# Paged attention in a two-layer kernel: page numbers loaded a batch ahead, new values behind their own keys, weight parts spread over a chunk, the output in its own buffer

### Which function is being tuned?

```python
q = jnp.einsum('bsd,ed->bse', x, Wq).reshape(64, 32, 32, 128)       # k, v: 8 heads
q = _rope(_rmsnorm(q, q_norm_w), pos);  k = _rope(_rmsnorm(k, k_norm_w), pos)
kc = k_cache[block_table].reshape(64, 512, 8, 128)                  # 16 pages of 32 keys; vc likewise
k_all = jnp.concatenate([kc, k], axis=1);  v_all = jnp.concatenate([vc, v], axis=1)
scores = jnp.where(valid, jnp.einsum('bqhd,bkhd->bhqk', q, k_all) * SCALE, -1e30)
o = jnp.einsum('bhqk,bkhd->bqhd', jax.nn.softmax(scores, axis=-1), v_all)
x2 = jnp.einsum('bse,de->bsd', o, Wo)
routing = jax.nn.softmax(x2 @ gate_w.T)
x = x + (x2 * (routing @ in_channel_scale) @ sign(weight).T) * (routing @ out_channel_scale) + bias
```

### What was edited?

The page numbers of a batch are loaded to registers behind the keys of the batch before, and the new values of a batch are begun behind its own keys. The first batch's pages and value gathers are put among the last key tiles of the projections. The four parts of a chunk's weights are made one every four tiles. In the output stage the result gets a buffer of its own, GpSimd adds the bias to the residual input ahead, VectorE adds the rest, and the last tile has steps cut in four. The diff, cut to its core:

```diff
         # projections, SyncE
-            for w in range(2):
-                chunk(NQ + w, w, keys)
+            chunk(NQ, 0, keys)
             sp.load(pages, d["table"].rearrange("(o n) -> o n", o=1)[:, 0:NPP])
-            for k in range(NPP):
+            def first_page(k):
                 page = sp.snap(pages[k], min_val=0, max_val=PAGES - 1)
                 sp.dma_start(t["kst0"][:, k, :, :].rearrange("p h n -> p (h n)"),
                              d["kT"][bass.ds(page, 1), :, :].rearrange("a p n -> (a p) n")).then_inc(t["k_in0"], 16)
+            g = NQ + 1
+            sp.wait_ge(wlo_ready, g * DC + DC)
+            load(g + 2, 1)
+            for tile in range(NT):
+                sp.wait_ge(stage_ready, g * NT + tile + 1)
+                keys(g, tile, tile % 2)
+                first_page(tile)
         # projections, GpSimd
-            with pool.Fori(1, NN // U) as turn:
+            CH = L // P
+            GATHER = 2 * CH
+            with pool.Fori(1, NN // U - GATHER) as turn:
                 for u in range(U):
                     body(turn, u)
-
-            for c in range(L // P):
+            for c in range(CH):
+                with pool.Fori(NN // U - GATHER + 2 * c, NN // U - GATHER + 2 * c + 2) as turn:
+                    for u in range(U):
+                        body(turn, u)
                 nc.gpsimd.indirect_dma_start(t["vst0"][:, c, :], None, d["v"],
                                              bass.IndirectOffsetOnAxis(t["vrows"][:, 0, c:c + 1], 0))\
         # projections, ScalarE: weights(g, w, turn, parts)
                 if started(turn):
                     act.wait_ge(proj_mm, (g - 1) * NT)
-                for c in range(DC):
-                    nc.scalar.activation(whi[w][:, c, :], wraw[w][:, c, :], ACT.Copy).then_inc(whi_ready, 1)
+                for c in parts:
+                    nc.scalar.activation(whi[w][:, bass.ds(c, 1), :], wraw[w][:, bass.ds(c, 1), :], ACT.Copy)\
+                        .then_inc(whi_ready, 1)
...
-                weights(g + 1, 1 - w, turn0 + w)
                 if peel:
+                    weights(g + 1, 1 - w, turn0 + w, [0])
                     for u in range(U):
                         norms(0, u)
                         if u >= 2:
                             copy_out(0, u)
                 with act.Fori(1 if peel else 0, NT // U) as k:
+                    weights(g + 1, 1 - w, turn0 + w, [k])
                     for u in range(U):
                         norms(g * (NT // U) + k, u)
                         copy_out(g * (NT // U) + k, u)
         # projections, VectorE: weights(g, w, parts) likewise
             def chunk(g, w, cos, sin, peel=False):
-                weights(g + 1, 1 - w)
                 if peel:
+                    weights(g + 1, 1 - w, [0])
                     for u in range(U):
                         norms(0, u, u, cos, sin)
                 with dve.Fori(1 if peel else 0, NT // U) as k:
+                    weights(g + 1, 1 - w, [k])
                     for u in range(U):
...
         # attention, SyncE
                 sp.dma_start(qst[i][:], d["qT"][bass.ds(b, 1), :, :].rearrange("a p n -> (a p) n")).then_inc(q_in[i], 16)
                 if not zero(b):
-
-                    sp.load(pages, d["table"].rearrange("(o n) -> o n", o=1)[:, bass.ds(b * NPP, NPP)])
...
+            def pages_of(g, j):
+                sp.load(pages, d["table"].rearrange("(o n) -> o n", o=1)[:, bass.ds((g * BT + j) * NPP, NPP)])
...
+            pages_of(0, 1)
             batch(0, 0, True)
-            batch(0, 1, True)
             sp.wait_ge(zeroed, 2)
             new_values(0, 0)
-            batch(0, 2)
-            new_values(0, 1)
-            batch(0, 3)
-            new_values(0, 2)
+            for j in range(1, BT):
+                batch(0, j, j < 2)
+                pages_of(0, j + 1)
+                new_values(0, j)
             with sp.Fori(1, NG - 1) as g:
                 for j in range(BT):
                     batch(g, j)
-                    new_values(g, j - 1)
+                    pages_of(g, j + 1)
+                    new_values(g, j)
             for j in range(BT):
                 batch(NG - 1, j)
-                new_values(NG - 1, j - 1)
+                if j < BT - 1:
+                    pages_of(NG - 1, j + 1)
+                new_values(NG - 1, j)
...
             load_heads(sp, d, 0, 0, t["raw0"], t["raw0_in"])
-            new_values(NG, -1)
         # output_ffn
+        fin = raw_scales[:, 0, :]
...
                 else:
                     sp.wait_ge(fin_ready, tile)
-                    sp.dma_start(d["out"][bass.ds((tile - 1) * P, P), :], att[:]).then_inc(fin_out, 16)
+                    sp.dma_start(d["out"][bass.ds((tile - 1) * P, P), :], fin).then_inc(fin_out, 16)
                 sp.dma_start(x1b[:], d["x1"][bass.ds(tile * P, P), :]).then_inc(x1_in, 16)
         # output_ffn, GpSimd
             def add(tile):
-                pool.wait_ge(scaled, tile + 1)
-                nc.gpsimd.tensor_tensor(att[:], att[:], bias1[:], ALU.add).then_inc(biased, 1)
-                pool.wait_ge(biased, tile + 1)
                 pool.wait_ge(x1_in, 16 * (tile + 1))
-                nc.gpsimd.tensor_tensor(att[:], att[:], x1b[:], ALU.add).then_inc(fin_ready, 1)
+                nc.gpsimd.tensor_tensor(x1b[:], x1b[:], bias1[:], ALU.add).then_inc(rest_ready, 1)
         # output_ffn, TensorE
+            def last_ffn():
+                tile = NT - 1
+                pe.wait_ge(att_ready, tile + 1)
+                pe.wait_ge(osc_ready, tile)
+                for c in range(DC):
+                    pe.transpose(psF[:, c * P:(c + 1) * P], att[:, c * P:(c + 1) * P], t["ident"][:]).then_inc(attT_mm, 1)
+                for c in range(DC):
+                    pe.wait_ge(attT_ready, tile + 1 + c)
+                    mm = pe.matmul(psZ[:, 0:NE], attT[:, c * P:(c + 1) * P], gate[:, c, :],
+                                   start=(c == 0), stop=(c == DC - 1))
+                mm.then_inc(logit_mm, 1)
+                pe.wait_ge(route_ready, tile + 1)
+                pe.transpose(psZ[0:KS, P:2 * P], route[:], t["ident"][:]).then_inc(routeT_mm, 1)
+                pe.wait_ge(routeT_ready, tile + 1)
+                for c in range(DC):
+                    mm = pe.matmul(psF[:, c * P:(c + 1) * P], scales[0:KS, 0, c * P:(c + 1) * P], routeT[0:KS, :],
+                                   start=True, stop=True)
+                mm.then_inc(in_mm, 1)
+                pe.matmul(psW[0][:], routeT[0:KS, :], scales[0:KS, 1, :], start=True, stop=True).then_inc(out_mm, 1)
+                for c in range(DC):
+                    pe.wait_ge(zlo_ready, tile + 1 + c)
+                    pe.matmul(psZ[:], zhi[:, c * P:(c + 1) * P], wb[:, c, :], start=(c == 0), stop=False)
+                    mm = pe.matmul(psZ[:], zlo[:, c * P:(c + 1) * P], wb[:, c, :], start=False, stop=(c == DC - 1))
+                mm.then_inc(ffn_mm, 1)
         # output_ffn, ScalarE
                     if not zero(tile):
-                        act.wait_ge(fin_out, 16 * tile)
+                        act.wait_ge(fin_ready, tile)
                     nc.scalar.activation(att[:], psW[u][:], ACT.Copy).then_inc(att_ready, 1)
...
+            for c in range(DC):
+                act.wait_ge(z_ready, tile + 1 + c)
+                nc.scalar.activation(zhi[:, c * P:(c + 1) * P], attT[:, c * P:(c + 1) * P], ACT.Copy).then_inc(zhi_ready, 1)
+            act.wait_ge(out_mm, tile + 1)
+            nc.scalar.activation(att[:], psW[0][:], ACT.Copy).then_inc(osc_ready, 1)
         # output_ffn, VectorE
                     dve.wait_ge(osc_ready, tile + 1)
                     nc.vector.tensor_tensor(att[:], psZ[:], att[:], ALU.mult).then_inc(scaled, 1)
+                    dve.wait_ge(scaled, tile + 1)
+                    dve.wait_ge(rest_ready, tile + 1)
+                    if not zero(tile):
+                        dve.wait_ge(fin_out, 16 * tile)
+                    nc.vector.tensor_tensor(fin, att[:], x1b[:], ALU.add).then_inc(fin_ready, 1)
...
+            tile = NT - 1
+            ffn(tile, 2)
+            lag = 2
+            for c in range(DC + lag):
+                if c < DC:
+                    part = slice(c * P, (c + 1) * P)
+                    dve.wait_ge(in_mm, tile + 1)
+                    nc.vector.tensor_tensor(attT[:, part], psF[:, part], attT[:, part], ALU.mult).then_inc(z_ready, 1)
+                if c >= lag:
+                    part = slice((c - lag) * P, (c - lag + 1) * P)
+                    dve.wait_ge(zhi_ready, tile + 1 + c - lag)
+                    nc.vector.tensor_tensor(zlo[:, part], attT[:, part], zhi[:, part].bitcast(F32), ALU.subtract)\
+                        .then_inc(zlo_ready, 1)
+            ffn(tile, 5)
```

More of the change, by code:

```diff
@@ L873, in _, with weights @@
         def _(act):
-            def weights(g, w, turn):
+            def weights(g, w, turn, parts):
                 act.wait_ge(w_in[w], 16 * (turn + 1))
```

(48 more changed lines are left out.)

### What did one profiled run look like?

One profiled execution on the slowest core, in us unless ns is written; L12 is line 12 of the kernel. 1 busy time (PEld: TensorE's weight loads), 2 busy tenths in 40 slices (PEclk: granted clock), 3 DMA queues, 4 the chain that ended last, 5 costly groups with the idle time before them and its releaser, 6 DMA issues. The chain is left out here.

```text
span 2601.5 us, 55001 instructions
## 1 busy us (share of the span) xinstructions
PE 2467.3 (95%) x15970; PEld 2203.0 (85%) x15970; DVE 1655.4 (64%) x4234; ACT 1558.7 (60%) x4377; POOL 770.8 (30%) x727
## 2 busy tenths in 40 slices
PE   6998999999989899999999999999999998999998
PEld 4787777878778799999999999999999886888886
DVE  6755555555530688888888888888888776333332
ACT  3324666666642677777877777777787765333331
POOL 5503777777750122212211222122122210101011
PEclk9999999999999899999999999999999998999999
DMA  3222333333342688888888888888888874323231
GB/s 114 85 70 70 96 96 111 96 94 97 110 136 105 213 276 261 282 281 277 273 284 274 271 267 285 277 275 280 277 277 273 279 266 181 106 97 105 97 105 36
DMA packets 367603, 484.83 MB, mean 186 GB/s; under 512 B 36608, under 2 KB 275456, under 8 KB 364848
## 3 DMA queue, kind: packets, MB, share of 16 engines
q1 hardware_dynamic: 311728, 315.66, 38.2%
q0 software_dynamic: 37376, 134.76, 15.0%
q10 hardware_dynamic: 18432, 33.56, 3.5%
HBM read 391.57 MB, written 92.27 MB: 186 GB/s over the span
## 5 line engine op out<-in xcount | busy, mean ns | idle before, releaser
L1230 PE MATMUL psO<-pT,vst 128*128 128x128 f32 x4096 | 542.5, 276 | 0.0
L1230 PEld LDWEIGHTS psO<-pT,vst 128*128 128x128 f32 x4096 | 499.4, 192 | 0.0
L1289 ACT ACTIVATE pT<-psTp 128x512 f32<-128x512 f32 x512 | 305.7, 597 | 259.2 <-PE psTp L1209 243.3
L1350 DVE TENSOR_TENSOR klo<-kst,khi 128x544 fp32r<-128x544 f32 x384 | 277.5, 723 | 190.4 <-PE psS L50 146.0
L1281 ACT ACTIVATE p_sb<-p_sb,negm 128x544 f32<-128x544 f32 x512 | 382.1, 746 | 19.5 <-DVE negm L1367 16.1
L1367 DVE CUSTOM_DVE_ANT_0 p_sb<-psS,mask 128x544 f32<-128x544 f32 x512 | 367.0, 717 | 0.0
L48 PE MATMUL psP<-whi,xThi 128*128 128x512 f32 x768 | 317.0, 413 | 11.8 <-ACT stage L930 8.0
L1209 PE MATMUL psTp<-ident,p_sb 128*128 128x128 f32 x2048 | 309.0, 273 | 0.0
L50 PE MATMUL psP<-whi,xTlo 128*128 128x512 f32 x768 | 303.3, 395 | 0.0
L49 PE MATMUL psP<-wlo,xThi 128*128 128x512 f32 x768 | 301.8, 393 | 0.0
L1158 POOL DMA_INDIRECT vst<-v_dram,rows x252 | 260.4, 1033 | 109.6 <-issue 60.8
(11 more groups left out here) (213 smaller groups left out, 4678.7 us busy)
## 6 DMA issues: line engine op xcount, KB each, us to landing
kst<-kT_dram SPq DMA_DIRECT2D x1024, 128.0 KB
qT_dram<-stage SPq DMA_DIRECT2D x128, 256.0 KB, 2.3
qst<-qT_dram SPq DMA_DIRECT2D x64, 512.0 KB, 7.1
oT_dram<-oT ACTq DMA_DIRECT2D x128, 256.0 KB, 4.1
raw<-oT_dram SPq DMA_DIRECT2D x32, 1024.0 KB, 6.4
wraw<-wqkv_dram SPq DMA_DIRECT2D x12, 1024.0 KB, 5.1
kTn_dram<-stage SPq DMA_DIRECT2D x32, 256.0 KB, 2.3
vn_dram<-stage SPq DMA_DIRECT2D x32, 256.0 KB, 2.0
```

The costliest lines, as they stand in the source:

```text
L1230: mm = pe.matmul(out[:, l % G4, :], vst[i][:, c, h * HD:(h + 1) * HD], pT[l % 4][:, c * P:(c + 1) * P], start=(l % G4 == 0 and c == 0), st ...
L1289: nc.scalar.activation(pT[l % 4][:], psT[l % 2][:], ACT.Copy).then_inc(pT_ready, 1)
L1350: nc.vector.tensor_tensor(klo[:, slot(l), :].rearrange("p (k n) -> p k n", n=PSIZE), kst[i][:, :, h, :], khi[:, slot(l), :].rearrange("p ( ...
```

### What were the times without the change?

| what | before |
|---|---|
| median time (3 runs) | 2602.59 us |
| the profiled execution, its own time | 2603.33 us |
| its span | 2601.5 us |
| TensorE busy | 2467.3 us, 95% |
| VectorE, ScalarE, GpSimd busy | 64%, 60%, 30% |
| granted TensorE clock, mean of the span | 0.986 |
| granted clock from 760 to 800 us | 0.87 |
| attention, first scores to last product with new values | 861.73 to 2155.3 us, 64 batches, 20.2 us each |
| in it, from 1000 to 2100 us: TensorE busy, DMA share | 1065.58 of 1100 us, 0.84 |
| projections' DMA share from 520 to 860 us | 0.33 |

### Did it help?

The kernel now needs 3.2% less time.

The change makes the kernel faster: 2521.72 us (median of 4 runs, 2520.7 to 2522.34) against 2604.98 us before (median of 4, the first three runs among them), a ratio of 0.9677 with a 95% interval of 0.9643 to 0.9712. The profiled execution took 2522.34 us, its span 2520.5 us. The forecast was 2549 us, between 2528 and 2580 us; the time lies under the range. 54 us of gain were forecast and 83 us came.

What follows compares the result with a forecast made beforehand. The prediction took TensorE, busy 95% of the span, as the bound where the change acts. Its terms, 30 + 7 + 14 + 10 + 3 - 6 - 4 = 54 us of gain, gave 2549 us, between 2528 and 2580.

Steps and rivals of the forecast that it cites:

- TensorE's named waits: TensorE's own idle time: 34.1 us for new values, 15.8 for GpSimd's turned tile, 15.3 for keys, 8.0 for a staging copy; removal shortens the span.
- Attention, 33 us: Attention: new values issued one batch sooner give 30 us, keys landing sooner 7, less 4 for what comes through nearly full SyncE.
- the load moves but does not shrink: SyncE in attention: the page-number load keeps its length in its new place, so SyncE fits with 0.7 us to spare.
- The page-number load: Between query issue and first page in attention: 6.85 us of SyncE; moving it wins back 7 of 15.3 us of key waits.
- SyncE nearly full: SyncE in attention works 18.99 us of a 20.2 us batch (19.7 without new-value waits); 0.7 us to spare, 4 us taken off.
- The slow side: Load behind 2 MB of keys grows from 6.85 to about 9 us, SyncE sets the batch, near 2630 us; slower by over 1%: 0.05.
- Projections, 24 us: Spread weight parts give 14 of 15.8 us; first pages and gathers among key stores give 8.0 and about 2 of lower clock.
- Attention's opening, 6 us more idle: Start of attention: a page-number load now stands ahead of the very first query issue, costing about 6 us more idle.
- The last tile, 3 us: Last tile: one VectorE addition for two on GpSimd, the first 1.26 us, and fewer serial steps give 3 us.

### Why was the prediction right in kind and too small?

The main cause of the gain is SyncE's order in attention. SyncE worked 19.6 us of each 20.2 us batch, and its new values reached TensorE late in 27 of 64 batches. Behind the pages the load of page numbers takes 2.8 us less, SyncE is free for 1.8 us of each batch, and no transfer is late behind attention's opening; with the old order put back in attention alone the kernel took 2577.5 us, which is 55.8 of the 83.3 us. The projections' new order is worth another 26.5 us. What was forecast, and what the runs show:

- **TensorE's named waits are what a change can win, 54 us in sum: right in kind, too small.** The kernel went from 2604.98 to 2521.72 us, 83.3 us less; the forecast was 2549 us, and the time lies below its range.
- **Attention, 33 us (30 for new values, 7 for keys, 4 taken off for a nearly full SyncE): this step failed; it gave 53.5 us.** All 34.1 us of waits for new values went, where 30 were counted, and 7.6 us of those for keys, where 7 were. Most of what is missing is in two terms. First, 11.5 us of TensorE's *busy* time went: the same matmuls took 1248.9 us before and 1237.4 us after, and a sum over idle time leaves that out. About half of it is the clock. Late in attention three stretches of 20 us, each behind idle time of TensorE of 2.6 to 4.1 us, had a granted clock of 0.91, which is 3 x 0.09 x 20 = 5.4 us; the new kernel's is 1.00 there. That the rest is each wait's restart of the overlapped matmuls is argued, not shown. Second, the 4 us taken off did not come, because the step "the load moves but does not shrink" was wrong.
- **The page-number load: it shrinks, and that is the main cause in attention.** In its old place, behind the query issue, its two instructions took 3.2 + 3.0 us of SyncE in each batch (medians); behind the pages 1.6 + 1.8 us. With only the load put back the kernel took 2540.3 us; with only the new values put back to their late place 2523.0 us; with both 2577.5 us; the new kernel takes 2521.7 us. So either part helps a full SyncE: the new values' place alone gives 37.2 us, the load's place alone 54.5 of 55.8 us. Before, SyncE waited 0.6 us in a batch of 20.2 us; after, 1.8 us in one of 19.25 us, and everything that it issues is in time. That the load's place works through SyncE's time, and not only by pages that are issued sooner, rests on one kernel, told below under SyncE nearly full. In its old place the load ran while GpSimd's gathers of cached values were in flight, with 62% of the DMA engines' time in the median; in its new place no gather was. With the load in its old place and small copies in place of the gathers it took 3.5 us; that kernel took 2518.8 us, with a third less DMA traffic in all. The Trainium skill, "DMA: Bandwidth & Descriptors", section "Latency and other measured facts", has the access latency of HBM rise with load, 0.2 us on average and 2 us under high load. The trace agrees that the latency of the same small read varies, 1.6 against 3.2 us for the pointer; but the traffic was equally high at both places (358 and 353 GB/s, medians over 57 and 55 loads), and the length went with the gathers.
- **The slow side, that the load would grow to 9 us behind 2 MB of keys: the traces show the opposite.** Behind the issue of 2 MB of keys in SyncE's own queue it took 3.3 us, against 6.2 us in its old place.
- **SyncE nearly full, with 0.7 us to spare in the new order: right in kind, wrong in size.** The 18.99 us that were counted are one batch up to the end of its new values; by its waits SyncE worked 19.6 us of the old batch, and in the new one 1.8 us are free. With the load behind the pages, late new values and five small stores more on SyncE in each batch, about 2.2 us, the kernel went from 2523.0 to 2637.9 us and waits for new values came to 84.3 us, though the pages were as early as before. Loads made twice, meant as the same test, added only a pointer load, 0.8 to 1.0 us of SyncE, and moved the time by +4.3, -1.0 and +2.6 us. Why 2.2 us cost 1.8 us a batch, when 1.8 us had been free, stays open.
- **Projections, 24 us (14 for weight parts, 10 for first pages and lower clock): right, 27.1 us.** With the projections put back alone the kernel took 2548.2 us, 26.5 us more. The waits for GpSimd's turned tile went from 15.8 to 1.3 us, the 8.0 us for the staging copy went altogether, and TensorE's busy time fell by 4.8 us.
- **Attention's opening, 6 us more idle: half of it.** From the end of the projections' stretch to the first scores pass 11.3 us instead of 8.5 us. The wait for the first keys grew by 2.7 us, from 7.7 to 10.4 us: the load there is a short one of 2.6 us.
- **The last tile, 3 us: right, 3.8 us.** One VectorE addition of 0.69 us in place of two of GpSimd of 1.26 us, and steps cut in four.

On the clock: after the 7.7 us of idle time that open attention, the granted clock of the kernel before was 0.50 from 860 to 870 us, the lower level of 1.2 GHz, and 1.00 again from 880 us. The Trainium skill, "TensorE: Matmul & The Clock Gate", section "What's actually happening", says that the throttled state is the default and activity releases it; the trace agrees.

### What carries over to other kernels?

Count the queue engine as a compute engine: add up its issues and register loads in one turn of the loop and set them against the bound engine's turn, since at 19.6 of 20.2 us its new values were late in 27 of 64 batches. Place a register load by what is in flight at that time, and expect its length to change with the place. When waits are taken away, the gain is the idle time and the slower matmuls behind it: here 42.0 and 11.5 us. When an instruction is added as a test, look for it in the trace: of three doubled loads only the pointer part ran.

### What did the runs show of the hardware?

- A load of 16 numbers to SyncE's registers took 3.3 us behind the pages' own transfers and 6.2 us beside another queue's gathers. The Trainium skill, "Runtime: NRT & Kernel Launch", section "Instruction fetch mechanics", gives about 200 ns a register; the traces show 2.96 us for 16, 0.19 us each, in the old place, which agrees, and 1.76 us, 0.11 us each, in the new one, where the measurement is about half the page's figure.
- The pointer load took 0.82 to 0.85 us (medians) directly behind another one, and 1.2 to 1.8 us behind the issue of new keys.
- The size of a transfer did not set what its issue costs SyncE: 0.40 us each for stores of 512 bytes (2.00 us for five), 0.54 us for pages of 128 KB (8.61 us for 16), 0.75 us for the new values' 32 KB (2.98 us for four).
